# The opening of a four-layer kernel: batch 0 of the first attention in banks of its own, and its weights split in pieces

### Which function is being tuned?

```python
# x, ctx: (16, 256, 256) float32; 16 query heads of 64 share one key head and one value head
def _L0_xattn_ref(Q, K, V, W_q, W_k, W_v, W_o):
    q = (Q @ W_q).reshape(B, Sq, 16, 64).transpose(0, 2, 1, 3)
    k = K @ W_k
    v = V @ W_v
    scores = jnp.einsum('bhqd,bkd->bhqk', q, k) / jnp.sqrt(jnp.float32(64))
    causal = jnp.tril(jnp.ones((Sq, Sk), dtype=bool))
    attn = jax.nn.softmax(jnp.where(causal, scores, -1e9), axis=-1)
    out = jnp.einsum('bhqk,bkd->bhqd', attn, v)
    return out.transpose(0, 2, 1, 3).reshape(B, Sq, 1024) @ W_o

x = x + tanh(g_xattn[0]) * _L0_xattn_ref(_layernorm(x), ctx, ctx, W_q, W_k, W_v, W_o)
x = x + tanh(g_ffn[0]) * _L0_ffn_ref(_layernorm(x), U1, V1, b1, U2, V2, b2)
x = x + tanh(g_xattn[1]) * _L1_xattn_ref(_layernorm(x), ctx, Wq, bq, Wk, bk, Wv, bv)
x = x + tanh(g_ffn[1]) * _L1_ffn_ref(_layernorm(x), w_gate, w_up, w_down)
```

### What was edited?

Batch 0's keys, values and v go through bank 1 and its transposed x through bank 2, with copies and subtractions reading them there. VectorE makes batch 0's normalised x in one `tensor_scalar` per tile, instead of GpSimd's subtraction and multiplication. The split of the query weights becomes two entries (`WQA`, `WQB`), loaded by two transfers, the second of which is issued after the first has landed; batch 1's x is loaded ahead of the second half and its context after the projection weights. The low part of the projection weights is made in four pieces between GpSimd's other work. Fewer `keep_clock` transposes are issued. The diff, with repeated signature edits (`src=prep_bank`, `dst=prep_bank`) left out:

```diff
 
+        raw_q = raw[:, 0, :].rearrange("p (k n) -> p k n", k=KD)
+
+        def wq_half(w, n):
+            return w[:, :, n * DK * PAIRS:(n + 1) * DK * PAIRS]
+
         splits = [(flat(WkvR), flat(WkvH), flat(WkvL), w_in[0], 32),
-                  (raw[:, 0, :], flat(WqH), flat(WqL), w_in[1], 16),
+                  (wq_half(raw_q, 0), wq_half(WqH, 0), wq_half(WqL, 0), w_in[1], 16),
+                  (wq_half(raw_q, 1), wq_half(WqH, 1), wq_half(WqL, 1), w_in[1], 32),
                   (raw[:, 1, :], flat(WoH), flat(WoL), w_in[2], 16),
                   (flat(U1R), flat(U1H), flat(U1L), w2_in[0], 32),
                   (V1R[:, :], V1H[:, :], V1L[:, :], w2_in[1], 32),
                   (V2R[:, :], V2H[:, :], V2L[:, :], w2_in[2], 32)] + [
                   (flat(w3R[2]), flat(wv3H), flat(wv3L), w3_in[2], 16)]
-        WKV, WQ, WO, SECOND, THIRD = 0, 1, 2, 3, 6
+        WKV, WQA, WQB, WO, SECOND, THIRD = 0, 1, 2, 3, 4, 7
 
...
             eng.wait_ge(w_high, i + 1)
-            eng.tensor_tensor(low, src, high.bitcast(F32), ALU.subtract).then_inc(wo_low if i == WO else w_low, 1)
+            eng.tensor_tensor(low, src, high.bitcast(F32), ALU.subtract).then_inc(w_low, 1)
 
...
                 load(0, 0)
-                for n, w in ((0, Wq0), (1, Wo0)):
-                    sp.dma_start(raw[:, n, :].rearrange("p (k n) -> p k n", n=w.shape[1]), wq_view(w)).then_inc(w_in[1 + n], 16)
-                load(1, 1)
+                sp.dma_start(wq_half(raw_q, 0), wq_half(wq_view(Wq0), 0)).then_inc(w_in[1], 16)
+                sp.dma_start(x_all[:, TB:2 * TB, :], x[1:2, :, :].rearrange("a (t p) d -> p (a t) d", p=P)).then_inc(x_in[1], 16)
+                sp.wait_ge(w_in[1], 16)
+                sp.dma_start(wq_half(raw_q, 1), wq_half(wq_view(Wq0), 1)).then_inc(w_in[1], 16)
+                sp.dma_start(raw[:, 1, :].rearrange("p (k n) -> p k n", n=D), wq_view(Wo0)).then_inc(w_in[2], 16)
+                sp.dma_start(ctx_sb[:, 1, :, :], ctx[1:2, :, :].rearrange("a (t p) d -> p (a t) d", p=P)).then_inc(ctx_in[1], 16)
 
...
 
+                def wo_quarter(n):
+                    src, high, low, landed, _ = splits[WO]
+                    cols = slice(n * 2 * D, (n + 1) * 2 * D)
+                    pool.wait_ge(w_high, WO + 1)
+                    pool.tensor_tensor(low[:, cols], src[:, cols], high[:, cols].bitcast(F32), ALU.subtract).then_inc(wo_low, 1)
+
                 def step(b0, r):
                     if there(b0, r):
                         normalise(b0, r, 1)
+                    if at(b0, r, 0):
+                        wo_quarter(1)
                     if at(b0, r, NQ - 7):
...
                         layernorm(nb)
+                    if at(b0, r, -1):
+                        wo_quarter(0)
                     if there(b0, r + 1):
                         normalise(b0, r + 1, 0)
+                    if at(b0, r, 0):
+                        wo_quarter(2)
+                        wo_quarter(3)
 
...
                     pool.sem_inc(s, CREDIT)
+                pool.sem_inc(xc_done, 1)
+                pool.sem_inc(xn_done, 1)
                 root(0)
-                layernorm(0)
                 pool.tensor_copy(ident16[:, :], ident[:, :]).then_inc(const_bf16, 1)
-                low_part(pool, WO)
                 loop(pool, step)
...
 
-                def kv(b, par):
+                def kv(b, par, src=prep_bank):
                     act.wait_ge(kv_mm, nth(b + 1))
                     for h in range(2):
-                        act.activation(k_sb[h * DK:(h + 1) * DK, par, :], prep_bank[0:DK, 0:SEQ], ACT.Copy)
+                        act.activation(k_sb[h * DK:(h + 1) * DK, par, :], src[0:DK, 0:SEQ], ACT.Copy)
                     act.wait_ge(v_mm, nth(b))
-                    act.activation(vT_sb[:, :], prep_bank[:, 0:SEQ], ACT.Copy).then_inc(kv_done, 1)
-
-                def v(b, par):
+                    act.activation(vT_sb[:, :], src[:, 0:SEQ], ACT.Copy).then_inc(kv_done, 1)
+
+                def v(b, par, src=prep_bank):
                     act.wait_ge(v_mm, nth(b + 1))
                     act.activation(v_sb[:, par, :].rearrange("p (t n) -> p t n", t=TB),
-                                   prep_bank[:, SEQ:2 * SEQ].rearrange("p (t n) -> p t n", t=TB)[:, :, DK:P], ACT.Copy).then_inc(v_done, 1)
+                                   src[:, SEQ:2 * SEQ].rearrange("p (t n) -> p t n", t=TB)[:, :, DK:P], ACT.Copy).then_inc(v_done, 1)
 
...
                     if at(b0, r, -2):
+                        v(0, 0, kv0_bank)
+                        high_part(act, WQB)
                         high_part(act, WO)
...
                 cT(0)
-                xT(0, 0)
-                high_part(act, WQ)
                 act.wait_ge(gates_in, 32)
                 act.activation(gates[:, :], gates[:, :], ACT.Tanh).then_inc(gates_done, 1)
-                kv(0, 0)
-                v(0, 0)
+                high_part(act, WQA)
+                xT(0, 0, xT0_bank)
+                kv(0, 0, kv0_bank)
                 loop(act, step)
...
                         stats(second, spar)
+                    if at(b0, r, -1):
+                        low_part(dve, WQB)
 
...
                 cT(0)
-                xT(0, 0)
-                low_part(dve, WQ)
+                dve.wait_ge(rstd_done, nth(1))
+                for t in range(TB):
+                    i = dve.tensor_scalar(xn[:, t, :], x_all[:, t, :], meanvar[:, t, 0:1], rstd[:, t:t + 1],
+                                          ALU.subtract, ALU.mult)
+                i.then_inc(x0_done, 1)
+                low_part(dve, WQA)
+                xT(0, 0, xT0_bank)
                 dve.wait_ge(gates_done, 1)
...
             def _(pe):
-                def turn(src, k):
+                def turn(src, k, dst=prep_bank):
                     for t in range(TB):
-                        i = pe.transpose(prep_bank[:, k * SEQ + t * P:k * SEQ + (t + 1) * P], src[:, t, k * P:(k + 1) * P], ident[:, :])
+                        i = pe.transpose(dst[:, k * SEQ + t * P:k * SEQ + (t + 1) * P], src[:, t, k * P:(k + 1) * P], ident[:, :])
                     return i
 
-                def xT(b):
-                    pe.wait_ge(xn_done, nth(b + 1))
-                    pe.wait_ge(cT_low, nth(b + 1))
+                def xT(b, dst=prep_bank):
+                    if dst is prep_bank:
+                        pe.wait_ge(xn_done, nth(b + 1))
+                        pe.wait_ge(cT_low, nth(b + 1))
+                    else:
+                        pe.wait_ge(x0_done, 1)
                     for k in range(KD):
-                        i = turn(xn, k)
+                        i = turn(xn, k, dst)
                     i.then_inc(xT_mm, 1)
...
 
-                def kv(b):
+                def kv(b, dst=prep_bank):
                     pe.wait_ge(cT_low, nth(b + 1))
-                    pe.wait_ge(xT_low, nth(b + 1))
+                    if dst is prep_bank:
+                        pe.wait_ge(xT_low, nth(b + 1))
                     n = 0
                     for k in range(KD):
                         for w, c in ((WkvH, cTH), (WkvL, cTH), (WkvH, cTL)):
-                            i = pe.matmul(prep_bank[:, 0:SEQ], w[:, k, :], c[:, k, :], start=(n == 0), stop=(n == 3 * KD - 1))
+                            i = pe.matmul(dst[:, 0:SEQ], w[:, k, :], c[:, k, :], start=(n == 0), stop=(n == 3 * KD - 1))
                             n += 1
                     i.then_inc(kv_mm, 1)
 
-                def v(b):
+                def v(b, dst=prep_bank):
 
                     pe.wait_ge(kv_done, nth(b + 1))
                     for t in range(TB):
-                        i = pe.transpose(prep_bank[:, SEQ + t * P:SEQ + (t + 1) * P], vT_sb[:, t * P:(t + 1) * P], ident[:, :])
+                        i = pe.transpose(dst[:, SEQ + t * P:SEQ + (t + 1) * P], vT_sb[:, t * P:(t + 1) * P], ident[:, :])
                     i.then_inc(v_mm, 1)
...
                     if isinstance(b0, int) and u == 0:
-                        pe.wait_ge(v_done, nth(1))
+                        pe.wait_ge(cT_low, nth(1))
+                        pe.wait_ge(w_low, WQA + 1)
+                    if isinstance(b0, int) and u == 2:
+                        pe.wait_ge(w_low, WQB + 1)
                     if at(b0, p, NQ - 2):
...
                         pe.wait_ge(kv_done, nth(b + 1))
+                    if isinstance(b0, int) and u == 0:
+                        pe.wait_ge(v_done, nth(1))
                     pe.wait_ge(q_done, nth(u + 1))
...
                     if at(b0, r, 0):
-                        keep_clock(20)
+                        keep_clock(16)
                     if there(b0, r + 1):
...
                         fold_weights()
-                    if at(b0, r, 0):
-                        keep_clock(10)
                     if there(b0, r):
                         pT(b0, r, 0)
                     if there(b0, r - 1):
-                        if isinstance(b0, int) and b0 * QB + r - 1 == 0:
```

(28 more changed lines are left out.)

### Where does the old version spend its time?

The page is one execution under the profiler, slowest core; times in us unless marked ns, Lnnn a source line. Parts: engine busy times, 40 slices in busy tenths (PEclk is TensorE's granted clock), DMA queues, the critical chain, the costliest instruction groups (busy, mean ns, idle before and its releaser), DMA issues. The chain is left out here.

```text
span 892.3 us, 22955 instructions
## 1 busy us (share of the span) xinstructions
PE 852.7 (96%) x6928; PEld 718.9 (81%) x6928; DVE 607.5 (68%) x2172; ACT 640.6 (72%) x1785; POOL 477.0 (53%) x973
## 2 busy tenths in 40 slices
PE   8899999999999999999999999989899998898897
PEld 7788998888889888888888876657798895566665
DVE  3466666666666666666667766666777776988885
ACT  4687777777887777778878678745444446888886
POOL 3655355455535554553554634275455555777771
PEclk9999999999999999999999999999999999999999
DMA  8410110011011101101012200000222210001011
GB/s 209 129 49 2 47 47 19 29 47 47 0 47 47 41 6 47 47 0 47 24 34 85 96 1 1 1 1 1 72 72 71 71 48 1 17 32 36 25 37 48
DMA packets 31411, 37.47 MB, mean 42 GB/s; under 512 B 6016, under 2 KB 22528, under 8 KB 31360
## 3 DMA queue, kind: packets, MB, share of 16 engines
q1 hardware_dynamic: 31072, 36.85, 12.8%
q10 hardware_dynamic: 288, 0.00, 0.0%
HBM read 24.26 MB, written 12.58 MB: 41 GB/s over the span
## 5 line engine op out<-in xcount | busy, mean ns | idle before, releaser
L545 POOL TENSOR_SCALAR probs<-probs,rowinv 128x128 f32<-128x128 f32 x256 | 97.1, 379 | 158.5 <-DVE rowinv L930 157.0
L704 ACT ACTIVATE probs<-probs,negmax 128x256 f32<-128x256 f32 x256 | 127.9, 500 | 0.0
L546 POOL TENSOR_SCALAR probs<-probs,rowinv 128x256 f32<-128x256 f32 x256 | 123.7, 483 | 0.0
L1280 PE MATMUL banks<-ident,probs 128*128 128x128 f32 x768 | 106.8, 274 | 2.5 <-POOL probs L546 2.5
L924 DVE CUSTOM_DVE_ANT_0 probs<-banks,mask 128x256 f32<-128x256 f32 x256 | 107.4, 419 | 0.0
L930 DVE RECIPROCAL rowinv<-rowsum 128x4 f32<-128x4 f32 x128 | 22.4, 175 | 119.4 <-ACT probs L704 119.3
L1267 PE MATMUL banks<-k_sb,q_sb 64*128 64x256 f32 (+1 forms) x1024 | 101.0, 337 | 0.7 <-ACT q_sb L695 0.4
L702 ACT ACTIVATE probs<-probs,negmax 128x128 f32<-128x128 f32 x256 | 100.8, 394 | 0.8 <-DVE negmax L924 0.8
L1267 PEld LDWEIGHTS banks<-k_sb,q_sb 64*128 64x128 f32 x1024 | 85.2, 187 | 15.4 <-issue 11.1
L1294 PE MATMUL banks<-probsT,v_sb 128*64 128x256 f32 (+1 forms) x1024 | 97.3, 332 | 0.0
L1280 PEld LDWEIGHTS banks<-ident,probs 128*128 128x128 f32 x768 | 87.1, 141 | 5.5 <-POOL probs L546 4.7
(11 more groups left out here) (239 smaller groups left out, 2391.9 us busy)
## 6 DMA issues: line engine op xcount, KB each, us to landing
x_all<-in_x_dram SPq DMA_DIRECT2D x16, 256.0 KB, 2.8
ctx_sb<-in_ctx_dram SPq DMA_DIRECT2D x16, 256.0 KB, 3.0
ctx_turned_high<-cTH SPq DMA_DIRECT2D x16, 256.0 KB, 2.4
ctx_turned_low<-cTL SPq DMA_DIRECT2D x16, 256.0 KB, 2.6
acH<-ctx_turned_high SPq DMA_DIRECT2D x16, 256.0 KB, 2.7
acL<-ctx_turned_low SPq DMA_DIRECT2D x16, 256.0 KB, 2.9
out_dram<-x_all SPq DMA_DIRECT2D x16, 256.0 KB, 2.1
raw<-in_L_xattn_W_q_dram SPq DMA_DIRECT2D x1, 1024.0 KB, 7.5
```

The costliest lines, as they stand in the source:

```text
L545: pool.tensor_scalar(probs[:, r, 0:P], probs[:, r, 0:P], rowinv[:, r, 0:1], 1.0, ALU.mult, ALU.mult)
L546: pool.tensor_scalar(probs[:, r, P:BLK], probs[:, r, P:BLK], rowinv[:, r, 1:2], 1.0, ALU.mult, ALU.mult).then_inc(norm_done, 1)
L704: act.activation(probs[:, r, P:BLK], probs[:, r, P:BLK], ACT.Exp, bias=negmax[:, r, 1:2], scale=-1.0, accum_out=rowsum[:, r, 1:2]).then_in ...
L1280: i = pe.transpose(pT_bank[h][:, n * P:(n + 1) * P], probs[:, r, c:c + P], ident[:, :])
```

### How long did it take before?

| | before |
|---|---|
| median of three runs | 893.86 us (890.43 to 896.59) |
| profiled execution, time / span | 894.13 us / 892.3 us |
| mean granted TensorE clock | 0.994 |
| TensorE matmul busy (PE) | 852.7 us, 96% of the span |
| ScalarE (ACT) / VectorE (DVE) / GpSimd (POOL) busy | 640.6 / 607.5 / 477.0 us |
| PE busy in 0 to 40 us, in stretches of 5 | 2.93, 4.37, 4.19, 4.70, 4.60, 2.99, 4.49, 5.00 us |
| of it `keep_clock`, 0 to 32 us | 14.8 us, 110 instructions |

### What did the forecast say?

The prediction took ScalarE's wait for the store of batch 0's low part, issued after all weight loads, to bound the opening. Sum: 893.9 + 1.2 (gap) - 0.6 (more ready) = 894.5 us, range 886 to 899.

### Faster or slower?

Change in run time: +0.32%.

| | before | after |
|---|---|---|
| median of 20 runs | 893.66 us (890.43 to 896.59) | 895.77 us (893.88 to 900.07) |
| ratio after / before | | 1.0032 (95% interval 1.0022 to 1.0043) |
| span of the profiled execution | 892.3 us | 893.4 us |

What follows compares the result with a forecast made beforehand.

Steps and rivals of the forecast that it cites:

- The early products: Opening, ahead of the first attention: first query product starts at 11.5 us, about 4 earlier; first normalising near 20, 8 earlier.
- The 8 us that do not arrive: At ScalarE's copy of batch 1's context: the first normalising's 8 us gain becomes a longer wait for batch 0's store.
- The gap: SyncE's load stream: waiting for the first half of the query weights costs 1.2 us, shifting the store and all behind.
- The 0.6 us back: After ScalarE's wait for the store: more is ready when ScalarE goes on, taking 0.6 us off the time.
- The way to slower: Opening: TensorE idles from about 23 to 31 us, its clock falls, 4.5 us of products double, gap is 2.5: 901 us.

### Why was the prediction right?

The forecast was no change within 1%, 894.5 us and slightly slower; the kernel takes 895.77 us against 893.66, ratio 1.0032 (1.0022 to 1.0043). The way and the mechanism were right. The slowdown was put at 0.6 us and is 2.1 us between the medians: two terms of the sum were off, and both the same way.

**The main cause.** ScalarE may not overwrite the turned context of batch 0 before its store to DRAM has landed, and that store stands in SyncE's stream behind all the weight loads of three layers. All that the change wins happens ahead of ScalarE's wait for that store, and the wait swallows it: 4.64 us before the change, 9.93 us after it. That is why nothing is won. The 0.3% that is lost is SyncE's new wait for the first half of the query weights, which makes the store later still; without that wait the changed kernel took 893.49 us (0.9998). With the store issued ahead of those loads, and the change otherwise untouched, the kernel took 888.01 us, 0.9936 of the kernel before; the same move without the change took 894.05 us (0.9996). So neither is worth anything alone. In the kernel before, GpSimd's 4.56 us for the low part of the projection weights, with batch 1's norm behind it, and the store ended at nearly the same time: the first normalising of probabilities started at 28.17 us, ScalarE's copy behind the store at 29.52.

**The early products.** The first query product was forecast for 11.5 us and started at 11.54; the first normalising for about 20 and started at 20.72 (15.89 and 28.17 before). The durations of the rows and the order on each engine were enough for that.

**The 8 us that do not arrive.** The step that decided the forecast was to look, on ScalarE, for the next operation that the change leaves untouched, the copy of batch 1's context, and to ask what released it: a DMA, not an engine. It held: the copy moved the other way, from 29.52 to 32.46 us.

**The gap.** SyncE now holds the second half of the query weights back until the first has landed. The forecast gave the hole that this leaves in the transfers 1.2 us, from the 2.6 us that a 64 KB load takes to land. This term of the sum was too small. The first half is 512 KB; it was issued at 2.78 us, and the second half went out at 8.56. SyncE issued nothing from 3.76 us (3.29 + 0.47, the end of its last issue) to 8.56, from 8 to 10 us the DMA engines moved 46 GB/s against 313 before, and the next layer's first weight load was issued at 10.11 us instead of 7.61. With the wait taken out and all else kept, ScalarE's copy started at 29.87 instead of 32.46 us, so the wait cost 2.6 us there, and the kernel took 893.49 us (0.9998): the wait is the whole of the measured slowdown within the intervals. The Trainium skill, "DMA: Bandwidth & Descriptors", section "Anatomy of one DMA — SWDGE (gpsimd) path", puts a fixed cost of about 2.0 us on a transfer that GpSimd issues, most of it for the completion to come back, whatever its size. SyncE issued the transfers here, so that figure is not theirs; the hole from 8 to 10 us is about as long, and no run here splits it into its parts. The Trainium skill, on the same page, section "Rules for kernel authors", advises to issue early and to wait late; the wait here did the opposite in a stream that everything else shares.

**The 0.6 us back.** The forecast took off 0.6 us because more would be ready when ScalarE goes on. On balance that did not show: from the copy to ScalarE's copy of the third head group's query product it took 4.60 us (32.46 to 37.06) against 4.32 before (29.52 to 33.84). TensorE resumed at the lower clock, and ScalarE now waited 0.63 us for that product. GpSimd's third and fourth quarters of the projection weights' low part, 2.51 us from 37.24, also stood in front of the next normalising, at 39.73.

**The way to slower.** It was said that the gap might be 2.5 us, and that TensorE might idle from 23 to 31 us and run on at half clock, at a price of 4.5 us more: 901 us. The gap came to 2.6 us and the idling came (25.86 to 33.58 us, then 0.50 granted), but the price of the clock did not: from ScalarE's copy to the third group's scores it is 0.9 us longer than before, clock and all, as ScalarE and not TensorE sets most of that stretch.

**What stays open.** What the lower clock costs in the opening. With 64 more filler transposes in TensorE's idle time the changed kernel still took 895.82 us (1.0017), but TensorE idled 3 us at their end and the clock fell all the same, so that run separates nothing. When the kernel before had only its store moved ahead, the clock fell to 0.50 behind almost the same start and the third group's scores came 1.6 us later (36.40 against 34.83), so the clock may take more than 0.9 us and something ready earlier may give part of it back. It is also open which pieces of the change make the 0.6% that it gives with the store moved ahead.

### What carries over to other kernels?

When a change starts a pipeline earlier, follow each engine in order to the first operation that the change does not touch, and see what released it; if that is a transfer, its place in the issuing queue decides, and here moving one store ahead of loads that nobody needed yet turned 0.3% slower into 0.6% faster. A wait put into a shared issuing stream delays all that stands behind it: here a separate semaphore did away with it. Two limits that end together hide each other, so test them together and one at a time.

### What did the runs show that was not expected?

GpSimd's first normalising of 128 x 128 takes 1.14 us in the kernel after (20.72 to 21.86), against 0.36 to 0.38 us for the same operation a little later and in the kernel before; VectorE's subtraction for the second half of the query weights runs meanwhile (20.43 to 21.63). The three other kernels tried with the split weights show the same 1.14 us in that place. That the two engines get in each other's way there is read off this coincidence; it was not tried by moving one of them. The Trainium skill, "GPSIMD Engine Reference", section "Specifications", says that the two share their SBUF interfaces and contend where a VectorE instruction has two SBUF inputs; that subtraction has two, so the rows agree with it.

The granted clock did not repeat between nearly equal openings. In the kernel before, TensorE was busy for 2.99 of the 5 us from 25 to 30 and the clock stayed at 1.00; with the store moved ahead it was busy for 3.01 us in the same pattern, 0.15 us later, and the clock was 0.50 from 32 to 34 us. The Trainium skill, "TensorE: Matmul & The Clock Gate", section "What's actually happening", knows two levels only, 2.4 and 1.2 GHz; the 0.50 of these rows is the lower one, and in-between values, such as 0.63 from 36 to 38 us in the kernel after, are stretches that hold both.

Much of the spread between executions of one kernel goes with that clock. Of the 29 executions of the kernel before that stand beside the experiments, the four with a mean granted clock of 0.996 took 892.1 to 892.4 us, the fourteen with 0.994 took 893.7 to 894.4, and the eleven with 0.991 to 0.993 took 894.7 to 895.2: 3 us in all, more than the change moves the median.

The issue of one transfer by SyncE mostly took 0.4 to 0.6 us, but that of `gb2` took 3.71 us before and 5.25 us after (from 16.67 us, behind the 4 KB load of `b1T`, whose own issue took 1.73 us); so loads of no urgency stood in front of the store with their long issue too. Moving them alone was not tried.
